# Moving the attention scores of a two-layer transformer kernel to another place in TensorE's order

### What does this kernel compute?

```python
def _L1_attn_ref(x, w_qkv, b_qkv, w_o, b_o):      # 8 heads of 32
    qkv = x @ w_qkv.T + b_qkv
    q, k, v = jnp.split(qkv, 3, axis=-1)
    ...
    scores = jnp.einsum('bhfc,bhtc->bhft', k, q)
    causal = jnp.triu(jnp.ones((s, s), dtype=bool))
    scores = jnp.where(causal[None, None], scores, MASKED_BIAS)
    attn = jax.nn.softmax(scores, axis=-2)
    vals = jnp.einsum('bhft,bhfc->bhtc', attn, v)
    ...
    return vals @ w_o.T + b_o

def _L1_ffn_ref(x, W, mask):
    return jnp.einsum('bsh,oh->bso', x, W * mask.astype(W.dtype))

...
x = x + _L1_xattn_ref(_layernorm(x, axis=-1), ctx_4096, L1_xattn_conv_w, L1_xattn_bn_gamma, L1_xattn_bn_beta)
x = x + _L1_attn_ref(_layernorm(x, axis=-1), L1_attn_w_qkv, L1_attn_b_qkv, L1_attn_w_o, L1_attn_b_o)
x = x + _L1_ffn_ref(_layernorm(x, axis=-1), L1_ffn_W, L1_ffn_mask)
```

### Which lines change?

The slot of `scores` goes from 2.006 to 1.872. The fraction 0.872 stands directly ahead of that of the feed-forward (0.877) and behind the turn of the mix (0.485). In a turn of the loop TensorE now does the scores of t-1 behind the turn of the mix of t and ahead of the feed-forward of t-3; values and first turn are neighbours. In the unrolled opening the scores of tile 2 now stand ahead of q, k and v of tile 3, those of tile 4 ahead of the feed-forward of tile 3, those of tile 5 ahead of project of tile 4, and those of tile 6 ahead of the feed-forward of tile 4. In the closing the scores of tile 14 move back into the loop and those of tile 15 ahead of the feed-forward of tile 13. The orders of the other engines stay as they are. `spread_k` signals after each half, and the scores wait for each half by itself.

```diff
-    "evac_qk": 1.500, ... "spread_k": 1.600, "scores": 2.006, "mask": 2.056, ...
+    "evac_qk": 1.500, ... "spread_k": 1.600, "scores": 1.872, "mask": 2.056, ...
...
             def spread_k(t, u):
                 pool.wait_ge(s["qk_ready"], t + 1)
                 for half in range(2):
-                    ins = pool.tensor_tensor(Kd(u)[:, half], ..., ALU.mult)
-                ins.then_inc(s["kd_ready"], 1)
+                    pool.tensor_tensor(Kd(u)[:, half], ..., ALU.mult).then_inc(s["kd_ready"], 1)
...
             def scores(t, u):
                 pe.wait_ge(s["qk_ready"], t + 1)
-                pe.wait_ge(s["kd_ready"], t + 1)
                 for half in range(2):
+                    pe.wait_ge(s["kd_ready"], 2 * t + 1 + half)
                     for j in range(TB):
...
             def evac_qk(t, u):
                 act.wait_ge(s["qk_filled"], t + 1)
-                wait(act, s["kd_ready"], t - LANES + 1)
+                wait(act, s["kd_ready"], 2 * (t - LANES + 1))
```

More of the change, by code:

```diff
@@ L1178 @@
     "rstd1": 0.773, "rows1": 0.929, "bias": 2.020, "turn1": 1.011, "xnT1": 1.045, "qkv": 1.310,
-    "evac_qk": 1.500, "evac_v": 1.762, "spread_k": 1.600, "scores": 2.006, "mask": 2.056, "shift": 2.136,
+    "evac_qk": 1.500, "evac_v": 1.762, "spread_k": 1.600, "scores": 1.872, "mask": 2.056, "shift": 2.136,
     "exps": 2.342, "turn_probs": 2.461, "spread_p": 2.571, "values": 2.919, "evac_ot": 2.919,
@@ L1729, in spread_k @@
                 for half in range(2):
-                    ins = pool.tensor_tensor(Kd(u)[:, half], QK[:, u, 2 + half].rearrange("p (j k) -> p j k", j=TB)
-                                             .unsqueeze(2).to_broadcast([P, TB, 4, L]),
-                                             jmask[:].unsqueeze(1).unsqueeze(3).to_broadcast([P, TB, 4, L]), ALU.mult)
-                ins.then_inc(s["kd_ready"], 1)
+                    pool.tensor_tensor(Kd(u)[:, half], QK[:, u, 2 + half].rearrange("p (j k) -> p j k", j=TB)
+                                       .unsqueeze(2).to_broadcast([P, TB, 4, L]),
+                                       jmask[:].unsqueeze(1).unsqueeze(3).to_broadcast([P, TB, 4, L]), ALU.mult)\
+                        .then_inc(s["kd_ready"], 1)
             def shift(t, u):
```

### Where does the old version spend its time?

One profiled execution on the slowest core, in us unless ns is written; L12 is line 12 of the kernel. 1 busy time (PEld: TensorE's weight loads), 2 busy tenths in 40 slices (PEclk: granted clock), 3 DMA queues, 4 the chain that ended last, 5 costly groups with the idle time before them and its releaser, 6 DMA issues. The chain is left out here.

```text
span 2030.3 us, 40270 instructions
## 1 busy us (share of the span) xinstructions
PE 1990.6 (98%) x12596; PEld 1634.9 (81%) x12596; DVE 1318.1 (65%) x4424; ACT 795.2 (39%) x2206; POOL 881.8 (43%) x1515
## 2 busy tenths in 40 slices
PE   9999999999999999999999999999999999888998
PEld 7989889898988989898898988989666666575665
DVE  5846648485574847557494755848577777667885
ACT  3444435444443534444353444434232232232332
POOL 6544636345453634545354454535332333233432
PEclk9999999999999999999999999999999999999999
DMA  7100000000000101001010100102100000000000
GB/s 289 48 26 26 31 15 31 25 32 25 25 31 15 37 20 32 24 25 31 15 42 15 34 23 25 31 18 73 47 1 1 1 0 0 32 1 22 17 21 27
DMA packets 28064, 62.78 MB, mean 31 GB/s; under 512 B 14257, under 2 KB 15473, under 8 KB 27042
## 3 DMA queue, kind: packets, MB, share of 16 engines
q1 hardware_dynamic: 27938, 61.46, 9.1%
HBM read 54.00 MB, written 4.29 MB: 29 GB/s over the span
## 5 line engine op out<-in xcount | busy, mean ns | idle before, releaser
L791 ACT ACTIVATE probs<-psLane,nmax 128x289 f32<-128x289 f32 x256 | 126.2, 498 | 476.9 <-DVE nmax L913 476.9
L953 DVE MAX8 top<-work 128x8 f32<-128x257 f32 x512 | 180.1, 413 | 2.7
L491 PEld LDWEIGHTS psLane<-posT,lanes 128*128 128x128 f32 x1536 | 177.3, 192 | 4.8 <-ACT QT L780 0.6
L491 PE MATMUL psLane<-posT,lanes 128*128 128x128 f32 x1536 | 179.4, 275 | 0.4 <-ACT QT L780 0.4
L1066 PE MATMUL psLane<-posT 128*128 128x512 f32 x384 | 167.7, 592 | 0.4 <-PEq L104 0.4
L938 DVE TENSOR_TENSOR X<-X,psLane 128x512 f32 (+1 forms) x15 | 10.3, 687 | 242.0 <-PE psLane L1066 242.0
L766 ACT ACTIVATE w_o<-psLane 128x384 f32<-128x384 f32 (+1 forms) x256 | 113.7, 452 | 89.9 <-PE psLane L544 88.9
L344 POOL TENSOR_TENSOR tails<-probs,unit 128x66 f32<-128x66 f32 x128 | 38.3, 299 | 250.6 <-ACT probs L791 250.1
L564 PE MATMUL psLane<-KT,QT 96*128 96x289 f32 x512 | 146.0, 406 | 0.0
L1066 PEld LDWEIGHTS psLane<-posT 128*128 128x128 f32 x384 | 72.4, 190 | 84.9 <-issue 84.9
L369 POOL TENSOR_TENSOR KT<-w_qkv 128x128 f32<-128x128 f32 x64 | 29.3, 458 | 251.4 <-ACT w_qkv L738 251.4
(11 more groups left out here) (243 smaller groups left out, 5129.4 us busy)
## 6 DMA issues: line engine op xcount, KB each, us to landing
hid<-in_ctxT SPq DMA_DIRECT2D x64, 514.0 KB, 3.5
y<-X SPq DMA_DIRECT2D x16, 256.0 KB, 2.0
X<-in_x SPq DMA_DIRECT2D x1, 3584.0 KB, 21.3
lanes<-in_WqT SPq DMA_DIRECT2D x4, 768.0 KB, 9.6
Vtail<-Vlat SPq DMA_DIRECT2D x128, 24.0 KB
posT<-in_WoT SPq DMA_DIRECT2D x1, 3072.0 KB, 13.2
w_qkv<-in_w_qkv SPq DMA_DIRECT2D x2, 1536.0 KB, 7.0
w_ffn<-in_w_ffn SPq DMA_DIRECT2D x2, 1024.0 KB, 7.1
```

Source lines behind the costliest of these rows:

```text
L491: mm = pe.matmul(out[:, P * r:P * r + P], WqT[:, c, w:w + P], xnT[:, c, :], start=(c == 0), stop=(c == DC - 1))
L791: act.activation(probs[:, g, :], psS[:, g % 2, 0:S], ACT.Exp, bias=nmax[:, g:g + 1], scale=XSCALE, accum_out=rsum[:, j % 2, g:g + 1]).then ...
L953: ins = dve.max(top[step // 2][:, c, :], src[:, c, :] if step == 1 else work[:, c, :])
```

### How long did it take before?

| what | value |
|---|---|
| time, median of 3 runs | 2031.61 us (2031.46 to 2031.78) |
| the profiled execution: its own time / its span | 2032.26 us / 2030.3 us |
| PE busy over the span | 1990.6 us (98%) |
| PE busy, 1900 to 1950 us (layer 1, loop) | 49.24 of 50.00 us |
| PE busy, 1800 to 1850 us (layer 1, opening) | 44.36 of 50.00 us |
| PE busy, 1950 to 2031 us (loop and closing) | 72.66 of 81.00 us |
| granted TensorE clock, mean | 0.996 of full speed |

### Did it help?

Run time went up by 0.54%.

The changed kernel takes 2041.22 us (median of 5 runs, 2039.62 to 2042.77) against 2031.61 us before (median of 5). The medians differ by 9.61 us (0.47%); the ratio on record is 1.0054 with a 95% interval of 1.0044 to 1.0065, so it is slower by about half a per cent. The profiled execution took 2041.22 us, its span is 2039.3 us.

What follows compares the result with a forecast made beforehand. The prediction took TensorE to set the pace in layer 1's loop. 3.6 us lost in the loop plus 2 in the opening, less 1.5 won in the closing, made 4.1 us lost: about 2035.7 us, range 2031.0 to 2040.0.

Steps and rivals of the forecast that it cites:

- The closing's term: Closing: tile 14's scores come a turn earlier, though their mask still waits behind tile 13's norm; 1.5 us won.
- The loop: Layer 1's loop: feed-forward 0.8 us later, 0.44 us of scores saved; 0.4 us lost a turn, nine times, 3.6 us.
- The opening: Opening: TensorE stands still some 2.8 us longer for tile 2's spread of k, part won back; 2 us lost.
- The strongest way to the other side: Closing's chain shortens by up to 5 of 7.23 us and the opening wins its delay back; some 2030.2 us.

### Why it is slower, and where the prediction was right and wrong

The main cause: the scores were moved ahead of work that was ready, to a place where their own input, GpSimd's spread of k, is not there yet, and TensorE takes its matmuls in order. They wait 12.1 us for it in layer 1 where they had not waited at all. With the same new order and the scores multiplying a constant tile, so that nothing waits for the spread, the kernel ran at 0.9979 of the time before (0.9969 to 0.9988) instead of 1.0054, and layer 1 fell from 238.75 to 223.69 us. The signal for each half, alone, measured 1.0007 (0.9997 to 1.0016).

The feed-forward shows the standing in line: its input was evicted at 1913.09 us, and it started at 1914.08, when the scores ahead of it had got their second half. The Trainium skill, "TensorE: Matmul & The Clock Gate", section "The mechanism", says that matmuls are strictly first in, first out, without reordering; the trace agrees, by 0.99 us in this turn.

The prediction forecast 2035.7 us, slower as the likeliest case, in three terms: 3.6 us lost in the loop, 2 us in the opening, 1.5 us won in the closing. The direction was right, and so was the mechanism of the first two terms, the wait for the spread of k. The closing's term had the wrong sign, the other two were too small, and the measured 2041.22 us lies just above the range's end of 2040.0. In layer 1 the three stretches lost 10.42 us where the forecast had 4.1.

- The loop. Forecast: 0.4 us a turn, from a feed-forward 0.8 us later and 0.44 us of scores saved behind the values. Measured: 0.67 us a turn (112.98 - 107.66 us over eight turns), 5.3 us. The term was mis-sized in both halves. In most turns the way from the turn of the mix to the feed-forward grew from 0.85 to 1.79 us, by 0.94: half of the scores had been put at half of 0.44 us, but a half that runs by itself takes 0.42 to 0.43. And of the 0.44 us behind the values only 0.26 came back: the scores had covered the eviction of the values, which project needs. From the values to project the turn fell by 0.36 us (1.50 to 1.14), and project itself takes 1.82 us up to the next q and k where it took 1.72. 0.94 - 0.36 + 0.10 is 0.68, the growth of the usual turn (13.44 to 14.12 us). One of the eight turns had no scores before and took 13.19 us, so some 0.25 us of the 5.3 is work that came over from the closing. With the new place in the loop alone the loop took 112.94 us, with the new places in opening and closing alone 107.66, as before: this term belongs to the loop's order and to nothing else.
- The opening. Forecast: TensorE stands still some 2.8 us longer ahead of q, k and v of tile 3, and part is won back; 2 us, and 0.4 more for the feed-forward of tile 4, which the prediction counted under the loop. Measured: 3.99 us. The longer wait was right: q and k of tile 3 start 2.94 us later, counted from those of tile 0. What failed is the winning back. Those q and k then took 5.46 us instead of 3.84, at a granted clock of 0.66, and by the feed-forward of tile 0 the delay had grown to 4.67 us. Only at project of tile 4, which had been slow before (3.65 us) and is not after (1.98), does it shrink.
- The closing. Forecast: 1.5 us won, because the scores of tile 14 come a turn earlier. Measured: 1.11 us lost. The step that failed is that the term looked at tile 14 alone; tile 15's earlier scores came in only as a further possible win. Its scores in the loop do win: with the new place in the loop alone the closing was 0.93 us shorter. But tile 15's scores now stand ahead of the feed-forward of tile 13, and their spread of k stands in GpSimd's order behind the shift of tile 14, which waits for the mask, which waits behind VectorE's norm of tile 13. The prediction had the mask wait behind this norm, but not tile 15's spread behind the mask. TensorE waits 1.36 and 0.48 us, and the feed-forward behind takes 5.15 us instead of 3.70. These 1.45 us decide the sign: at 3.70 us the closing would have been some 0.34 us shorter than before (an estimate, 1.45 - 1.11), still far from 1.5.

The strongest way to the other side that the prediction named had been a closing shorter by up to 5 us. Even in the kernel whose scores wait for no spread the closing was only 2.02 us shorter (23.86 against 25.88), and the eight turns were no shorter than before (107.52 against 107.66 us). So the loop, which TensorE fills, had nothing to win from earlier scores.

What stays open is how much of the clock's part (net 1.4 us of the 10.4 in the two traces) is a consequence of the waits. The two slow stretches came right behind the long waits, came again with the new places in opening and closing alone (5.47 and 5.40 us), and were gone in the kernel whose scores wait for no spread. But there a slow stretch appeared elsewhere (the feed-forward of tile 0, 5.29 us, behind waits of 1.57 and 0.69 us for other engines). No run here separates the waits from the clock.

### What carries over to other kernels?

In the loop here, which one engine fills, moving an operation earlier won nothing even when it waited for nothing (107.52 against 107.66 us). Ask first when its last input lands in that turn, and compare that time with the start that the new place gives it; price a part that will run by itself as a part by itself. Then ask what the operation had been covering at its old place: here it hid the eviction that the next product needed. In unrolled edges follow the input's own engine one step further back, since its order may put another tile's late work ahead of it.

### What did the runs show of the hardware?

Behind waits of 2.66 and 0.48 us in the opening of layer 1 TensorE's granted clock fell to 0.66 of full speed; behind those of 1.36 and 0.48 us in the closing it fell to 0.53 over 2.5 us, close to the lower level of 1.2 GHz, and the eight feed-forward matmuls there took 5.15 us instead of 3.70. In the opening TensorE had been busy 2.16 of the 5.30 us before it fell, with no single wait over 2.66 us. The Trainium skill, "TensorE: Matmul & The Clock Gate", section "A second HAM failure mode: psum-queue depth-cycling", tells of a kernel that cycles through PSUM banks, where frequent short idle times between groups of matmuls send the clock up and down. The trace agrees in so far as the clock fell here behind idle times of 0.48 to 2.66 us; that they have to be frequent, or that PSUM has a part in it, no run here shows.

The slow stretches change places between kernels: project of tile 4 in the kernel before (3.65 us) and with the signals alone (3.58), not with the new place in the loop alone (1.98), though TensorE's order ahead of it in layer 1 is the same there. So one slow stretch more or less in a single trace, some 1.6 us, is no evidence for an order.
